# Splitting the parameter steps between two normalisation stages into two chains, and moving two tile copies to ScalarE

**Trace summary.** How to read it: one execution, slowest core, us unless ns; L and a number is a source line. 1 busy time by engine, 2 the same in 40 slices (tenths; PEclk the granted TensorE clock), 3 DMA queues, 4 the chain that set the end, 5 groups by cost and what they waited for, 6 DMA issues and landing times.

```text
span 2751.8 us, 34775 instructions
## 1 busy us (share of the span) xinstructions
PE 2146.9 (78%) x12978; PEld 1066.4 (39%) x12978; DVE 2031.2 (74%) x2280; ACT 1397.8 (51%) x1754; POOL 966.4 (35%) x557
## 2 busy tenths in 40 slices
PE   0000089999999999996999999956777999888894
PEld 0000033333333333332555555546775555444452
DVE  8999989999999999997988888840003665555452
ACT  1111178988889888985777777720001221221110
POOL 1000033566466456545765666621000222111121
PEclk9999999999999999998999999988898999999997
DMA  9999779999999999988777777779998999999999
GB/s 400 431 431 421 323 225 337 344 344 354 339 340 353 331 344 345 348 292 322 264 275 275 274 266 271 261 255 333 393 394 331 404 417 417 417 418 417 417 417 384
DMA packets 420187, 957.95 MB, mean 348 GB/s; under 512 B 13996, under 2 KB 326108, under 8 KB 375932
## 3 DMA queue, kind: packets, MB, share of 16 engines
q1 hardware_dynamic: 230332, 594.31, 57.5%
q0 software_dynamic: 52208, 201.95, 18.4%
q10 hardware_dynamic: 137488, 159.53, 17.3%
HBM read 662.00 MB, written 293.60 MB: 347 GB/s over the span
## 4 chain that ended last, share of the span: by engine, by line
PE 29%; DMA 15%; DVE 5%; issue 2%; another core or an unknown queue 0%; ACT 0%; SPq 0%; POOL 0%; ACTq 0%; DVEq 0%
DMA out<-arena 8%; PE psum L1075 8%; PE psum L956 8%; PE psum L1049 5%; PE psum L1004 4%; DMA arena<-modes_in 4%; PE psum L970 3%; DVE arena L1226 3%; DMA arena<-modes_out 2%; PE psum L1065 2%; DVE arena L1246 1%; DMA arena<-x_scratch 1%; DVE arena L1373 0%; DVE arena L1285 0%
## 5 line engine op out<-in xcount | busy, mean ns | idle before, releaser
L472 PE MATMUL psum<-mix_u,wcur 128*64 128x512 f32 x2048 | 880.0, 592 | 1.6 <-DVE mix_u L566 1.5
L472 PE MATMUL psum<-mix_v,wcur 128*64 128x512 f32 x2048 | 880.0, 592 | 0.0
L1075 PE MATMUL psum<-tab_irow_icol,inv_t 128*128 128x512 f32 x1024 | 492.1, 604 | 49.5 <-ACT inv_t L1197 45.6
L472 PEld LDWEIGHTS psum<-mix_u,wcur 128*64 128x64 f32 x2048 | 278.1, 136 | 589.4 <-issue 581.3
L1373 DVE TENSOR_TENSOR arena<-arena,psum 128x1024 f32<-128x1024 f32 x256 | 312.3, 1220 | 229.6 <-PE psum L1075 220.9
L1389 POOL TENSOR_TENSOR arena<-arena 128x1024 f32<-128x1024 f32 x128 | 350.2, 2744 | 227.3 <-PE psum L956 183.0
L384 POOL COPY mix_v<-mix_u 64x2321 f32<-64x2321 f32 x128 | 380.3, 2971 | 27.6 <-PE psum L472 19.7
L723 DVE SCALAR_TENSOR_TENSOR tiles<-psum,pcur,tiles 128x2048 f32<-128x2048 f32 x128 | 300.5, 2348 | 45.7 <-PE psum L472 45.3
L511 ACT ACTIVATE tiles<-tiles,pcur 128x2048 f32<-128x2048 f32 x128 | 268.1, 2095 | 104.3 <-DVE tiles L730 99.3
L288 DVE BATCH_NORM_STATS2 stats<-tiles 128x6 f32<-128x512 f32 x512 | 305.3, 676 | 13.2 <-DMA tiles<-x 13.0
L730 DVE SCALAR_TENSOR_TENSOR tiles<-tiles 128x2048 f32<-128x2048 f32 x128 | 311.5, 2434 | 4.0
(11 more groups left out here) (186 smaller groups left out, 2065.1 us busy)
## 6 DMA issues: line engine op xcount, KB each, us to landing
arena<-x_scratch SPq DMA_DIRECT2D x254, 1024.0 KB, 8.9
mix_u<-x SPq DMA_DIRECT2D x120, 1280.0 KB, 9.3
tiles<-x SPq DMA_DIRECT2D x64, 2048.0 KB, 12.4
x_scratch<-tiles ACTq DMA_DIRECT2D x128, 1024.0 KB, 9.1
out<-arena POOLq DMA_DIRECT2D x128, 1024.0 KB, 41.8
arena<-L_conv_w_real POOLq DMA_DIRECT2D x7, 4096.0 KB, 22.2
arena<-L_conv_w_imag POOLq DMA_DIRECT2D x7, 4096.0 KB, 31.0
arena<-modes_in SPq DMA_DIRECT2D x8, 2048.0 KB, 32.9
```

Of the source, the lines that this page charges most:

```text
L472: last = nc.tensor.matmul(bank(k * 4 + q, 512, C, e * C), wcur[j][:, e, m * C:(m + 1) * C], taps[e][:, r0:r0 + 2, m:m + W], start=(m == 0) ...
L1075: last = nc.tensor.matmul(bank(n % 2 * 2 + a), TS[n % 2][:, a * P:(a + 1) * P], icol, start=True, stop=True)
```

**Timings so far.**

| what | value |
|---|---|
| median of 3 runs | 2757.01 us (2754.14 to 2757.51) |
| the profiled execution's own time | 2753.78 us |
| its span in the trace | 2751.8 us |
| mean granted TensorE clock | 0.959 of full |
| busy in the span: PE | 2146.9 us (78%) |
| DVE | 2031.2 us (74%) |
| ACT | 1397.8 us (51%) |
| POOL | 966.4 us (35%) |

**Computes.**

```python
def _L0_conv_ref(x, mlp1_w, mlp1_b, mlp2_w, mlp2_b, sa1_w, sa2_w, bn_gamma, bn_beta):
    y = jnp.einsum('bwhc,dc->bwhd', xp, mlp1_w) + mlp1_b
    x1 = _shift1(y[..., :c])
    x2 = _shift2(y[..., c:2 * c])
    mean = jnp.mean(x, axis=(0, 2, 3))
    var = jnp.var(x, axis=(0, 2, 3))
    xn = (x - mean[:, None, None]) * jax.lax.rsqrt(var + EPS)[:, None, None]
    xn = xn * bn_gamma[:, None, None] + bn_beta[:, None, None]
    wbn = jax.lax.stop_gradient(jnp.abs(bn_gamma) / jnp.sum(jnp.abs(bn_gamma)))
    x3 = jax.nn.sigmoid(xn * wbn[:, None, None]) * x
    a = jnp.sum(x1, axis=(1, 2)) + jnp.sum(x2, axis=(1, 2))
    hat = jnp.einsum('bc,dc->bd', jax.nn.gelu(jnp.einsum('bc,dc->bd', a, sa1_w), approximate=False), sa2_w)
    bar = jax.nn.softmax(hat.reshape(b, 2, c), axis=1)
    out = bar[:, 0][:, None, None, :] * x1 + bar[:, 1][:, None, None, :] * x2
    o = jnp.einsum('bwhc,dc->bwhd', out, mlp2_w) + mlp2_b
    return jnp.transpose(o, (0, 3, 1, 2)) * x3

x = x + _L0_conv_ref(_gn(x), ...)
x = x + _L1_conv_ref(_gn(x), ...)
```

**Patch.** The steps are split into two lists, each with its own counting semaphore: STEPS (prep) holds what leads to the weights, and SIDE (side) the batch norm, scale and bias of the gate. VectorE issues SIDE's steps in between those of STEPS. mb and w2s get a semaphore of their own (masked), as does the matmul that spreads diag (spread_r, now into bank 5). The doubling of tile 0 moves behind all eight rhs products. TensorE's weight matmuls for pictures 2 to 7 wait for the two batch norm sums' readers (gwbn), which share a bank with them. GpSimd pads tiles 0 to 2, then waits for wall_set and starts its copies at tile 2; ScalarE makes the upper copies of tiles 0 and 1, and moves low(2) and centre(2) behind gate(0).

```diff
-            STEPS = ("spread", "st", ..., "cs_copy", "bmean", "bmean8", ..., "A", "mr", "mrb", "Bneg", "Bias", "npsum", "td", ...
+            STEPS = (... "rdiffr", "chan_sums", "cs_copy", "npsum", "td",
+                     "pooled", "pool_copy", "pool_t", "at", "squeeze", "gelu", "excite", "h0", "hmax", "l0",
+                     "exps", "esum", "rsum", "bar", "bar_t", "bart", "shift_in", "z", "zb", "shift_out", "cb",
+                     "cbr", "rhs", "mats", "wall")
+            SIDE = ("mr", "mrb", "diag", "bmean", "bmean8", "var_r", "dev_c", "var_rr", "dev_c2", "bvar", "bsum",
+                    "absg1", "absg2", "bn_sums", "bveps", "bstd", "brstd", "wbn", "gwbn", "kscale", "A", "p0",
+                    "Bneg", "Bias")
...
# GpSimd
-                    pad(0)
-                    for n in range(NI):
+                    for n in range(3):
+                        pad(n)
+                    pool.wait_ge(wall_set, 1)
+                    for n in range(2, NI):
                         if n + 1 < NI:
                             pad(n + 1)
                         up(n)
...
# TensorE
-                    pe.wait_ge(prep, at_("bn_sums"))
-                    nc.tensor.matmul(psum[:, 3584:3585], chan, col[:, 4:5], start=True, stop=True)
-                    nc.tensor.matmul(psum[:, 3585:3586], halfones, col[:, 6:7], start=True,
-                                     stop=True).then_inc(prep, 1)
...
+                    pe.wait_ge(side, by_("diag") + 1)
+                    nc.tensor.matmul(bank(5), ones[0:C, :], diag[:, :, :].rearrange("p b c -> p (b c)"),
+                                     start=True, stop=True).then_inc(spread_r, 1)
                     pe.wait_ge(prep, at_("bar_t"))
...
                     pe.wait_ge(prep, at_("shift_in"))
-                    nc.tensor.matmul(bank(1, B), w1t[:, :], sm[0:C, 12, :], start=True, stop=True)
-                    nc.tensor.matmul(bank(2), ones[0:C, :], diag[:, :, :].rearrange("p b c -> p (b c)"),
-                                     start=True, stop=True).then_inc(prep, 1)
+                    pe.wait_ge(side, by_("mrb") + 1)
+                    nc.tensor.matmul(bank(1, B), w1t[:, :], sm[0:C, 12, :], start=True,
+                                     stop=True).then_inc(prep, 1)
+
+                    pe.wait_ge(side, by_("bn_sums"))
+                    nc.tensor.matmul(psum[:, 3584:3585], chan, col[:, 4:5], start=True, stop=True)
+                    nc.tensor.matmul(psum[:, 3585:3586], halfones, col[:, 6:7], start=True,
+                                     stop=True).then_inc(side, 1)
...
                     pe.wait_ge(later, 1)
+                    pe.wait_ge(side, by_("gwbn"))
                     for b in range(2, B):
                         last = mats_of(b)
...
# ScalarE
+                    def up(n):
+
+                        act.wait_ge(padded, n + 1)
+                        k = TAPS * PITCH - 1
+                        nc.scalar.activation(V[n % NV][C:P, 0:k], U[n % NU][C:P, SHIFT:SHIFT + k],
+                                             ACT.Copy).then_inc(up_done, 1)
...
-                    act.wait_ge(prep, at_("bstd"))
-                    act.activation(col[:, 3:4], col[:, 2:3], ACT.Sqrt).then_inc(prep, 1)
                     low(0)
                     act.wait_ge(prep, at_("gelu"))
                     act.activation(gt[:, :], bank(2, B, C), ACT.Gelu).then_inc(prep, 1)
                     act.wait_ge(prep, at_("exps"))
                     act.activation(soft[:, 3:5, :], soft[:, 1:3, :], ACT.Exp).then_inc(prep, 1)
+                    up(0)
                     centre(0)
-                    for n in range(1, 3):
-                        low(n)
-                        centre(n)
+                    act.wait_ge(side, by_("bstd"))
+                    act.activation(col[:, 3:4], col[:, 2:3], ACT.Sqrt).then_inc(side, 1)
+                    low(1)
+                    up(1)
+                    centre(1)
                     gate(0)
+                    low(2)
+                    centre(2)
...
# VectorE
+                    dve.wait_ge(side, by_("mr"))
+                    v.tensor_copy(params[:, 0:B, 2], bank(4, B))
+                    v.tensor_tensor(mr, bank(4, B), r, ALU.mult).then_inc(side, 1)
...
                     dve.wait_ge(prep, at_("cs_copy"))
                     v.tensor_copy(sm[:, 21:24, :].rearrange('p a b -> p (a b)'), bank(6, 3 * B)).then_inc(prep, 1)
-                    dve.wait_ge(prep, at_("bmean"))
-                    v.reduce_sum(col[:, 0:1], sm[:, 21, :], axis=AX_X).then_inc(prep, 1)
...             # and all further batch norm steps, which go between pool_copy, at, h0, and behind rhs
-                    double(0)
...
                     for b in range(2, B):
                         last = rhs_of(b)
                     last.then_inc(later, 1)
+                    double(0)
+                    dve.wait_ge(side, by_("brstd"))
+                    v.reciprocal(col[:, 11:12], col[:, 3:4]).then_inc(side, 1)
+                    dve.wait_ge(side, by_("wbn"))
+                    v.reciprocal(col[:, 7:8], psum[:, 3585:3586]).then_inc(side, 1)
...
+                    dve.wait_ge(side, by_("Bias"))
+                    v.tensor_copy(params[:, 0:B, 1], col[:, 14:15].to_broadcast([P, B])).then_inc(side, 1)
...
                     dve.wait_ge(wall_set, 1)
+                    dve.wait_ge(side, len(SIDE))
                     take(0, 0)
```

More of the change, by code:

```diff
@@ L295, in _, with by_ @@
                     nc.vector.tensor_copy(raw[:, :, 4:6], erow[:, :].rearrange("p (b e) -> p b e", e=2))
[L299 to L306, removed]
+            STEPS = ("spread", "st", "group_mean", "dev", "dev2", "devar", "group_var", "veps", "std", "rstd",
+                     "nmean", "cdiff", "rdiff", "cdiffr", "rdiffr", "chan_sums", "cs_copy", "npsum", "td",
+                     "pooled", "pool_copy", "pool_t", "at", "squeeze", "gelu", "excite", "h0", "hmax", "l0",
[4 more added lines that the diff above has]
+                    "Bneg", "Bias")
             def at_(name):
                 return STEPS.index(name)
+            def by_(name):
+                return SIDE.index(name)
+            side, masked, spread_r = sem("prep_side"), sem("prep_masked"), sem("prep_spread_r")
             prep = sem("prep")
@@ L592, in _ @@
                     v.tensor_tensor(sm[:, 10, :], sm[:, 20, :], r, ALU.mult).then_inc(prep, 1)
+                    dve.wait_ge(prep, at_("nmean"))
+                    dve.wait_ge(side, by_("mr"))
+                    v.tensor_copy(params[:, 0:B, 2], bank(4, B))
+                    v.tensor_tensor(mr, bank(4, B), r, ALU.mult).then_inc(side, 1)
+                    dve.wait_ge(side, by_("mrb"))
+                    v.tensor_scalar(sm[:, 12, :], mr, -1.0, None, ALU.mult).then_inc(side, 1)
                     dve.wait_ge(prep, at_("cs_copy"))
@@ L637, in _ @@
-                    v.tensor_copy(params[:, 0:B, 1], col[:, 14:15].to_broadcast([P, B]))
-                    v.tensor_copy(params[:, 0:B, 2], bank(4, B)).then_inc(prep, 1)
                     dve.wait_ge(prep, at_("npsum"))
-                    v.tensor_scalar(sm[:, 31, :], sm[:, 21, :], float(NPIX), None, ALU.mult)
-                    v.tensor_tensor(diag[:, :, :], ident[0:C, 0:C].unsqueeze(1).to_broadcast([C, B, C]),
-                                    sm[0:C, 6, :].unsqueeze(2).to_broadcast([C, B, C]), ALU.mult).then_inc(prep, 1)
+                    v.tensor_scalar(sm[:, 31, :], sm[:, 21, :], float(NPIX), None, ALU.mult).then_inc(prep, 1)
@@ L651, in _ @@
                     last.then_inc(mean_set, 1)
+                    dve.wait_ge(side, by_("diag"))
+                    v.tensor_tensor(diag[:, :, :], ident[0:C, 0:C].unsqueeze(1).to_broadcast([C, B, C]),
+                                    sm[0:C, 6, :].unsqueeze(2).to_broadcast([C, B, C]), ALU.mult).then_inc(side, 1)
+                    dve.wait_ge(prep, at_("npsum"))
+                    dve.wait_ge(side, by_("bmean"))
+                    v.reduce_sum(col[:, 0:1], sm[:, 21, :], axis=AX_X).then_inc(side, 1)
+                    dve.wait_ge(side, by_("bmean8"))
+                    v.tensor_scalar(col[:, 1:2], col[:, 0:1], 1.0 / B, None, ALU.mult).then_inc(side, 1)
+                    dve.wait_ge(side, by_("var_r"))
+                    v.tensor_tensor(sm[:, 24, :], var, r, ALU.mult).then_inc(side, 1)
+                    dve.wait_ge(side, by_("dev_c"))
+                    v.tensor_scalar(sm[:, 25, :], nmean, col[:, 1:2], None, ALU.subtract).then_inc(side, 1)
+                    dve.wait_ge(side, by_("var_rr"))
+                    v.tensor_tensor(sm[:, 26, :], sm[:, 24, :], r, ALU.mult).then_inc(side, 1)
                     dve.wait_ge(prep, at_("pool_copy"))
                     v.tensor_copy(asb[:, :], psum[0:B, 0:C]).then_inc(prep, 1)
+                    dve.wait_ge(side, by_("dev_c2"))
+                    v.tensor_tensor(sm[:, 27, :], sm[:, 25, :], sm[:, 25, :], ALU.mult).then_inc(side, 1)
```

(40 more changed lines are left out.)

**Outcome.** New time over old: 0.996, so close to no change.

| | before | after |
|---|---|---|
| median | 2757.84 us (20 runs) | 2747.02 us (20 runs) |
| span of the profiled execution | 2751.8 us | 2743.3 us |
| first conv matmul starts | 369.27 us | 359.19 us |
| last conv matmul starts | 1250.36 us | 1240.76 us |

The ratio is 0.996 with a 95% interval of 0.9954 to 0.9966, which is 11.0 us of 2757.84 (9.4 to 12.7).

The account below looks back on a forecast made before the run. TensorE was taken to pace the conv stage, with a serial chain of tiny steps before it. Savings of 11.8 us less 1.8 and 0.4 given back net 9.6 us; predicted 2747.4 us, range 2743.5 to 2752.0.

Parts of the forecast that it names:

- TensorE sets the pace of the conv stage: Conv stage, 369.27 to near 1250: TensorE waits 1.5 us in all, so the first matmul's gain should reach the stage's end.
- The batch norm steps leave the weights' branch: Serial chain before the conv stage: batch norm work saves 7.6 us, the diag product 0.7, the four td steps 1.9.
- The doubling of tile 0 leaves the place between bart and z: Between softmax result and shift: the doubling (2.52 us) leaves, the small matmul needs about 0.9 of it; 1.6 us saved.
- Given back: Before the first conv matmul: weight matmuls 2 to 7 wait for doubling and two reciprocals, 1.8 us; interleaved steps cost 0.4.
- ScalarE, with two copies more, does not stop TensorE: Conv stage's start: despite two upper copies, about 2.1 us each, ScalarE has tile 2 ready near 366, when conv 0 ends.
- The rival: Conv stage: GpSimd's copies meet doublings more often, VectorE's tile takes 7.6 us against TensorE's 6.9; 2766 us; slower given 0.03.

**Why the prediction was right.**

**Main cause.** The gain is the earlier start of the conv stage, 10.1 us of the measured 11.0 (9.4 to 12.7), and nothing else that the runs could measure. The order of the steps alone brings the start 5.4 us forward, and taking GpSimd's copies from beside them another 4.7. In four kernels the time follows that start within its interval:

| kernel | first conv matmul, against before | time, against before (interval) |
|---|---|---|
| two chains, GpSimd's copies left in the parameter steps | -5.4 us | -5.2 us (-7.4 to -2.8) |
| only the copies moved, old chain | -3.7 us | -3.6 us (-6.1 to -1.4) |
| the change | -10.1 us | -11.0 us (-12.7 to -9.4) |
| the change with a 9.12 us product ahead of the rhs products | -0.2 us | +0.6 us (-2.5 to 3.9) |

The first column is from one execution of each kernel. In those with two chains the twelve weight matmuls ahead of the first conv matmul took 4.32, 4.75 and 5.46 us, so some tenths of it say nothing.

The forecast of 2747.4 us lies 0.4 us from the measured 2747.02. That closeness is luck: the median before rose from 2757.01 to 2757.84 with more executions, and the gain is known to within 1.7 us only.

**TensorE sets the pace of the conv stage, so what its first matmul gains reaches the end.** Right. TensorE waited 1.5 us of some 880 before and 2.1 after, and the last conv matmul of the changed kernel starts 9.6 us sooner. With a 9.12 us product put back ahead of the weights the kernel took 0.6 us more than before (-2.5 to 3.9).

**The batch norm steps leave the weights' branch: 7.6 us, diag 0.7, the four td steps 1.9.** Right. These 10.2 us were to be seen at td's end; the matmuls behind td start at 339.92 instead of 349.95, 10.0 us sooner. A part of it is not order but the absence of GpSimd's copies: with only the copies moved, the scale step fell from 2.11 to 0.23 us and td from 2.33 to 0.40. Not all of the 7.6 us was batch norm: the product mr (L630 before, L618 after) and its negation (L632, L620), 0.3 us together, feed z and with it the weights. They left the place all the same, since the change has them at 338.26 and 338.45, where VectorE waits for the matmul of the channel sums.

**The doubling of tile 0 leaves the place between bart and z: 1.6 us.** Somewhat small, and half its reason was missing. The gap from bart to z fell from 2.88 to 0.85 us, by 2.0. The forecast had only the small matmul beside the doubling. The matmul that spreads diag was there too: it took 2.05 us and ended at 359.16, the doubling at 359.29, and z waited for both. With only the copies moved the doubling fell to 1.36 us and VectorE waited another 1.04 us for that matmul. The change gained the place and moved both; no run moved the doubling alone. With mb and w2s out of the wait too, bart to rhs fell by 2.7 us (5.42 to 2.76).

**Given back: 1.8 us for the weight matmuls of pictures 2 to 7 behind the doubling and two reciprocals, 0.4 for interleaved steps.** Right in kind, each 0.2 to 0.3 too small. The rhs products start 12.1 us sooner and the first conv matmul 10.1: 2.0 us given back. The interleaving cost 0.7 us on the way there: the copy of the pooled sums stands 0.2 us further behind its matmuls, since VectorE was in a batch norm step, and the GELU 0.46 us further behind the copy that feeds it, since ScalarE was still loading its table after the first lower copy. The forecast net was 9.6 us at the first conv matmul; it measured 10.1, and the time moved by 11.0 (9.4 to 12.7). That the net came so near is in part errors that cancel: the gain between bart and the rhs products was 1.1 us larger than forecast, and each of the other three terms was 0.2 to 0.3 less favourable.

**ScalarE, with two copies more, does not stop TensorE.** Right: tile 2 was centred at 365.1 and conv 0 ended near 366.3, and TensorE's only waits in the stage, 2.1 us, were for VectorE's doubling.

**The rival: GpSimd enters the stage without its lead, its copies meet VectorE's doublings more often, and VectorE becomes slower than TensorE (2766 us).** It did not come. The groups of the two traces, 370 to 1238 us, the first pair before and the second after (busy us, mean ns of one | idle before):

```profile
L730 DVE SCALAR_TENSOR_TENSOR tiles<-tiles 128x2048 f32<-128x2048 f32 x125 | 304.7, 2437 | 3.9
...
L566 DVE COPY mix_u<-mix_u 64x2321 f32<-64x2321 f32 x126 | 217.5, 1726 | 4.0
```

```profile
L759 DVE SCALAR_TENSOR_TENSOR tiles<-tiles 128x2048 f32<-128x2048 f32 x127 | 314.6, 2477 | 3.9
...
L588 DVE COPY mix_u<-mix_u 64x2321 f32<-64x2321 f32 x126 | 206.0, 1635 | 3.9
```

The doubling's mean fell from 1726 to 1635 ns and the last step's rose from 2437 to 2477: held time went from one step to the other, and the two together took 4.16 us a tile before and 4.11 after. VectorE still stands idle before its step that waits for TensorE (42.7 us in all before, 44.6 after), so TensorE stays the slower one.

**What to carry to other kernels.**

In a serial chain of small steps between two big stages, first ask of every step which result of the next stage needs it: here 7.6 us of the chain fed, but for 0.3, only the gate, and moving them beside matmuls cost 0.7 us. Then look at what other engines do in those microseconds: the same chain with GpSimd's copies beside it started the next stage 4.7 us later, so the order alone was worth about half of the 10.1. A copy or wait that ends almost together with another one gives next to nothing until both are moved; and whether the start's gain reaches the end is read from the waits of the engine that paces the next stage.

**What the runs showed of the hardware.**

Some steps of VectorE that have all their operands in SBUF are held until GpSimd's copy ends, however small they are. In the run with two chains and GpSimd's copies left, a product of 8 x 64 elements with both inputs in SBUF took 1.10 us instead of 0.21 and ended with the copy, while the product before it, with one input in PSUM, took its 0.21 in the middle of the same copy. By the Trainium skill, "SBUF — State Buffer", section "Who interferes with whom", a VectorE instruction with two SBUF inputs contends with a GpSimd instruction that reads SBUF, and one with at most one SBUF input outside the 2-port modes does not. The trace agrees, with these 1.10 and 0.21 us.

It works both ways, and it is also seen in the middle of the conv stage. In the changed kernel, again from its timelines of VectorE and GpSimd:

```profile
396.73 1.36 DVE L588 COPY mix_u<-mix_u 64x2321 f32<-64x2321 f32 x1
398.13 4.09 DVE L759 SCALAR_TENSOR_TENSOR tiles<-tiles 128x2048 f32<-128x2048 f32 x1
...
396.88 3.19 POOL L389 COPY mix_v<-mix_u 64x2321 f32<-64x2321 f32 x1
```

GpSimd's copy starts while VectorE's doubling runs and takes 3.19 us instead of 2.12; the step of VectorE behind it is then held by that copy and takes 4.09 instead of 2.29. Here the one that came first finished, and the other waited. The same section of the Trainium skill has it that whoever issues first gets the shared pair of ports for the whole instruction; these rows agree.
